# Two ScalarE copies of a graph-layer step turned into DMAs on the load queue, in a graph layer followed by a mixture of experts

## The chip, the core and the metric

The kernel runs on one core of one Trainium2 chip. The metric is the device time of one execution in microseconds (us), lower is better. A time is given as the median of several runs; the profile is that of one more execution.

## The reference, cut to what matters

Eight batches of 1024 nodes with 128 features each pass a graph layer and then a router with two experts out of eight.

```python
def graph_layer(x, adj):                       # x [8, 1024, 128], adj [8, 1024, 1024]
    norm  = (adj.sum(-1) + 1e-6) ** -0.5       # per node
    f_hom = norm * (adj @ (norm * (x @ theta)))
    gate  = sigmoid(x @ W_t + b_t)
    return elu(gate * f_hom + (1 - gate) * (x @ W_h))

def experts(x):                                # 8 experts, hidden 512, the best 2 of each row
    s = x @ Wg.T + bg
    top, at = top_k(s, 2)
    p = softmax(top)
    return sum(p_k * (relu(x @ W1[e_k].T + b1[e_k]) @ W2[e_k].T + b2[e_k]) for k in (0, 1))

x1  = x + graph_layer(layernorm(x), adj)
out = x1 + experts(layernorm(x1))
```

## The kernel before

**Two stages.** The graph stage takes one batch per step, b = 0 to 7; `par` is b % 2 and picks one of two buffers. The expert stage takes 136 tiles of 128 routed rows, in 17 turns of eight tiles. Every engine has its own instruction list; they meet only at semaphores.

**A step of the graph stage.** TensorE (PE) aggregates batch b over the adjacency (L595), projects batch b+1 (L580), turns and routes batch b-1. ScalarE (ACT) evacuates the sums into `z_sb` (`hom_evac`, L767), takes the elu's exponential, writes the normed rows of batch b-1 into `payload[:, par, 0]` (`second_norm`, L778) and evacuates the projections of batch b+1 (L752, L754) after GpSimd has delivered their norms. At the end of the step come the two plain copies: `copy_rows(b-1)` (L786) copies the rows of `payload[:, par, 0]` to `payload[:, par, 1]`, as each row is sent to two experts; `keep(b-1)` (L791) copies the finished x1 of the batch out of `z_sb` into its place in `x1`, over the input rows. Both move 512 KB and take all 128 partitions. VectorE (DVE) finishes x1 (`residual`, L1006 and L1007), takes its mean and variance (`row_stats`, L952 and L955), sums the adjacency's columns (`sums`, L967 for the first quarter, L970 and L971 for the others), picks the two experts and the row's slots (`place_rows`, L1061), and forms the degree (L984). In step b it sums quarter 0 of batch b+2 just ahead of `combine(b, par, 1)` (L994 to L997), quarter 1 behind it, quarters 2 and 3 at the head of step b+1.

**GpSimd (POOL)** issues the scatters: 16 indirect DMAs per batch, of 128 rows each, from `payload` into the tensor `routed` in the chip's main memory (L460). In step b it sends batch b-2: three scatters, then `second_rstd(b-1)` and `second_shift(b-1)` (L440 to L450), three scatters, then `first_norm(b+1)` (L422 to L432), ten scatters. The first scatter of a batch waits for `copied`, the counter of `copy_rows`, and for the slots. The scatters of batches 6 and 7 are spread over the first 56 tiles of the expert stage.

**SyncE (SP)** issues nearly all loads, in one in-order list: for each batch from 2 on the turned input (`load_turned`, L268), the rows (`load_rows`, L261), and four quarters of the adjacency of 1 MB each (`load_adj`, L275), where quarter q waits until PE has used quarter q of the batch two before. Behind the last batch it waits for the expert tables and for the scatters of batches 0 to 4, and issues `load_turn(0)`: per tile 128 routed rows (`rt`, L322) and the tile's weights (`w1`, L323), 16 DMAs in all. Then come the expert bias `b2` (L343), which VectorE waits for ahead of its first expert result (L1256), and the later turns, where the DMAs of a slot wait until ScalarE has scaled that slot's last result (L869).

**The change over of the two stages.** ScalarE's last step has `copy_rows(6)` and `keep(6)` ahead of `hom_evac(7, 1)`. In the expert stage's turn 0 further work on batch 7 stands between the tiles (`beside`): `elu_exp(7)` at tile 0, `keep(7)` at tile 1, `turned_evac(7)` at tile 2 (L718), `second_norm(7)` at tiles 4 to 7, `copy_rows(7)` at tile 8. On TensorE `turn_x1(7)` stands at tile 2 and waits for VectorE's first two expert results.

Of the kernel before, what the change touches and what calls it, by code (L numbers as in the profile page):

```python
# [35 lines left out]
def build(nc, x, x_t, adj_t, weights, b_gate, b_router, w1b_t, w2_t, b2, out):  # L36
    B, _, TD = x.shape
    D = P
# [32 lines left out]
    with ExitStack() as ctx:  # L71
# [135 lines left out]
        x1_kept = sem("x1_kept")  # L207
        picked_ready, ranked = sem("picked_ready"), sem("ranked")
        p_exp_ready = sem("p_exp_ready")
        slots_ready, shift_ready, copied = sem("slots_ready"), sem("shift_ready"), sem("copied")  # L210
# [48 lines left out]
        def _(sp):  # L259
# [18 lines left out]

            load_rows(0, 0)
# [13 lines left out]
            with sp.Fori(1, B // 2) as r:  # L293
                for par in range(2):
                    load_turned(2 * r + par, par)
                    load_rows(2 * r + par, par)
                    load_adj(2 * r + par, par)

# [45 lines left out]
            with sp.Fori(1, FULL_TURNS - 2) as i:  # L344
                load_turn(i)
# [33 lines left out]
        def _(pool):  # L379
# [72 lines left out]
            def scatter(b, par, which, first=False):  # L452

                if first:
                    pool.wait_ge(copied, b + 1)
                    pool.wait_ge(slots_ready, b + 1)
                    held()
                for n in which:
                    k, t = n // T, n % T
                    pool.indirect_dma_start(  # L460
                        routed[:, :], bass.IndirectOffsetOnAxis(ap=slot[:, par, k, t:t + 1], axis=0),
                        payload[:, par, k, t, :], None).then_inc(scattered[par], 16)
# [7 lines left out]
            def step(b, par, prev=2, nxt=True):  # L470

                if prev > 1:
                    scatter(b - 2, par, range(0, 3), first=True)
# [3 lines left out]
                if prev > 1:  # L477
                    scatter(b - 2, par, range(3, 6))
                if nxt:
                    first_norm(b + 1, 1 - par)  # L480
                if prev > 1:
                    scatter(b - 2, par, range(6, K * T))
# [13 lines left out]
            step(2, 0)  # L496
            pad_ids()
            with pool.Fori(1, B // 2 - 1) as i:
                step(2 * i + 1, 1)
                step(2 * i + 2, 0)  # L500
            step(B - 1, 1, nxt=False)
# [12 lines left out]
            def late(n):  # L514

                b = B - 2 + n // (K * T)
                scatter(b, b % 2, range(n % (K * T), n % (K * T) + 1), first=(n % (K * T) == 0))
# [196 lines left out]
        def _(act):  # L714
# [42 lines left out]
            def hom_evac(b, par, h):  # L757

                act.wait_ge(hom_ready, 2 * b + h + 1)
                if h == 0:  # L760

                    if not isinstance(b, int) or b >= 2:
                        act.wait_ge(turned, 2 * (b - 1))
                        act.wait_ge(x1_kept, b - 1)
# [17 lines left out]

            def copy_rows(b, par):

                act.wait_ge(x2n_ready, b + 1)
                act.activation(payload[:, par, 1, :, 0:D], payload[:, par, 0, :, 0:D], ACT.Copy  # L786
                               ).then_inc(copied, 1)

            def keep(b, par):

                act.activation(x1[:, cols(b * TD, TD)], z_sb[:, par, :, :].rearrange("p t d -> p (t d)"), ACT.Copy  # L791
                               ).then_inc(x1_kept, 1)
# [19 lines left out]
            def step(b, par, r, prev=True, nxt=True):  # L812
# [9 lines left out]
                hom_evac(b, par, 0)  # L822
# [74 lines left out]
            def beside(c):  # L897
# [3 lines left out]
                if c == 1:  # L901
                    act.wait_ge(x1_ready, 2 * B)
                    keep(B - 1, 1)
# [6 lines left out]
                if c == 8:  # L910
                    copy_rows(B - 1, 1)
# [14 lines left out]
        def _(dve):  # L926
# [405 lines left out]
            for h in range(2):  # L1332
# [3 lines left out]
                dve.wait_ge(y_last_loaded[h], 16 * K)  # L1336
                link(dve.tensor_tensor(y_in[:, 2, 0, at], y_in[:, 2, 0, at], y_in[:, 2, 1, at], ALU.add))
# [37 lines left out]
```

## Time and profile before

| | us |
|---|---|
| median of 3 runs | 549.18 |
| lowest and highest | 547.56, 549.22 |
| the profiled execution, device time | 548.3 |
| its span, first to last instruction | 546.5 |

The page of the profile gives the busy time of each engine. Timelines give the start and the length of each instruction, and in brackets how long its engine sat idle ahead of it and what ended that. A row with "x4" merges four neighbours, and its length runs from the first to the end of the last. POOL is GpSimd, SPq the DMA issues of SyncE. The graph stage lies between 0 and 249 us, the expert stage behind it.

### The profile page before, as it was taken

How to read it: one execution, taken by the hardware profiler on the slowest of the kernel's cores; microseconds unless marked ns; L12 is line 12 of the kernel's file. 1: busy time of each engine (PE TensorE's matmuls, PEld its weight loads, DVE VectorE, ACT ScalarE, POOL GpSimd, SP SyncE). 2: the span in 40 equal slices, each digit the busy share in tenths (PEclk: the TensorE clock that was granted, in tenths of full speed). 3: DMA queues.
4: the chain of work that ended last, by engine and by line, in shares of the span. 5: the costliest groups of instructions: out<-in, count | busy, mean ns of one | idle time of the engine just before them, and what ended most of it. 6: DMA issues, size and time to landing. Idle time of an engine off the chain costs nothing.

```text
span 546.5 us, 15328 instructions
## 1 busy us (share of the span) xinstructions
PE 483.9 (89%) x3914; PEld 450.2 (82%) x3915; DVE 359.0 (66%) x1277; ACT 329.2 (60%) x1137; POOL 334.6 (61%) x363
## 2 busy tenths in 40 slices
PE   3799999896979899798789999999999999999950
PEld 1497988695868779598778999999999999999950
DVE  2686999593977859677578554544454546767745
ACT  5546878683967778467364655555555655555530
POOL 4111618888787878887576777777645444445540
PEclk9999999897999989898899999999999999999995
DMA  8998375644576641136476878869777788999738
GB/s 339 419 342 322 136 278 171 238 157 184 189 257 202 206 164 35 34 104 217 109 204 170 224 224 228 229 195 275 215 225 207 212 274 283 301 291 314 252 121 336
DMA packets 61479, 121.38 MB, mean 222 GB/s; under 512 B 10240, under 2 KB 29952, under 8 KB 57216
## 3 DMA queue, kind: packets, MB, share of 16 engines
q1 hardware_dynamic: 51696, 99.29, 57.9%
q0 software_dynamic: 8448, 17.45, 8.8%
q10 hardware_dynamic: 1296, 4.19, 1.9%
q8 instruction: 15, 0.25, 0.2%
q14 instruction: 24, 0.20, 0.1%
HBM read 98.21 MB, written 22.69 MB: 221 GB/s over the span
## 4 chain that ended last, share of the span: by engine, by line
PE 50%; POOL 19%; issue 10%; DVE 8%; ACT 6%; DMA 4%; SPq 2%; DVEq 0%; POOLq 0%; ACTq 0%; PEldq 0%
PE bank L677 19%; PE bank L689 18%; POOL routed L460 9%; PE bank L595 7%; POOL rstd L442 3%; PE bank L580 3%; PE bank L667 2%; POOL norm_rstd L429 2%; POOL norm_rstd L422 2%; DMA adj_sb<-expert_out 1%; ACT z_sb L767 1%; DMA expert_out<-adj_sb 1%; DMA adj_sb<-routed 1%; DVE adj_sb L1267 1%; DVE col_sum L970 1%
## 5 line engine op out<-in xcount | busy, mean ns | idle before, releaser
L510 POOL DMA_INDIRECT expert_out<-adj_sb x136 | 131.3, 965 | 93.0 <-ACT adj_sb L869 72.3
L460 POOL DMA_INDIRECT routed<-payload,slot x128 | 135.6, 1059 | 50.3 <-issue 46.1
L677 PE MATMUL bank<-w_sb,adj_sb 128*128 x1088 | 146.4, 278 | 5.3 <-ACT x_t L718 1.9
L689 PE MATMUL bank<-adj_sb 128*128 128x128 f32 x1088 | 145.9, 278 | 1.4 <-ACT adj_sb L865 1.4
L677 PEld LDWEIGHTS bank<-w_sb,adj_sb 128*128 128x128 f32 x1088 | 133.2, 193 | 8.0 <-issue 7.5
L595 PEld LDWEIGHTS bank<-f_hom,adj_sb 128*128 128x128 f32 x1024 | 128.7, 201 | 12.8 <-issue 7.0
L689 PEld LDWEIGHTS bank<-adj_sb 128*128 128x128 f32 x1088 | 134.5, 195 | 1.6 <-ACT z_sb L767 1.6
L595 PE MATMUL bank<-f_hom,adj_sb 128*128 128x128 f32 x1024 | 132.9, 287 | 2.9 <-DVE f_hom L1227 2.9
L869 ACT ACTIVATE adj_sb<-adj_sb 128x128 f32<-128x128 f32 x136 | 54.7, 402 | 117.9 <-DVE adj_sb L1256 115.9
L1267 DVE TENSOR_SCALAR adj_sb<-bank,adj_sb 128x128 f32<-128x128 f32 x272 | 82.8, 346 | 44.3 <-PE bank L689 39.5
L875 ACT ACTIVATE adj_sb<-bank,adj_sb 128x128 f32<-128x128 f32 x272 | 82.7, 354 | 1.4 <-PE bank L689 1.4
L580 PE MATMUL bank<-w_centred_sb,x_t_sb 128*128 128x384 f32 x128 | 59.1, 573 | 25.5 <-ACT het_gate L754 23.1
L1256 DVE TENSOR_TENSOR adj_sb<-bank,adj_sb 128x128 f32<-128x128 f32 x136 | 39.7, 292 | 62.5 <-PE bank L677 53.1
L580 PEld LDWEIGHTS bank<-w_centred_sb,x_t_sb 128*128 128x128 f32 x128 | 23.1, 216 | 42.7 <-ACT het_gate L754 36.0
L752 ACT ACTIVATE f_hom<-bank,norm_x_rstd 128x128 f32<-128x128 f32 x56 | 20.6, 368 | 39.9 <-POOL norm_x_rstd L432 22.0
L865 ACT ACTIVATE adj_sb<-bank 128x128 f32<-128x128 f32 x136 | 37.3, 275 | 3.2 <-PE bank L667 3.2
L667 PE MATMUL bank<-ident,adj_sb 128*128 128x128 f32 x136 | 37.5, 277 | 1.6 <-DMA adj_sb<-routed 1.1
L994 DVE TENSOR_TENSOR z_sb<-z_sb,het_gate 128x512 f32<-128x512 f32 x16 | 11.0, 690 | 33.5 <-ACT z_sb L767 33.4
L970 DVE TENSOR_TENSOR col_sum<-col_sum,adj_sb 128x1024 f32<-128x1024 f32 x24 | 29.3, 1221 | 2.3 <-DMA adj_sb<-in_adj_t 1.3
L754 ACT ACTIVATE het_gate<-bank,norm_rstd 128x256 f32<-128x256 f32 x64 | 30.3, 473 | 0.0
L971 DVE TENSOR_TENSOR col_sum<-col_sum,adj_sb 128x1024 f32<-128x1024 f32 x24 | 29.4, 1225 | 0.8
L778 ACT ACTIVATE payload<-z_sb,shift,rstd 128x128 f32<-128x128 f32 x64 | 25.8, 494 | 3.3 <-POOL shift L450 3.3
(133 smaller groups left out, 522.2 us busy)
## 6 DMA issues: line engine op xcount, KB each, us to landing
adj_sb<-in_w1b_t SPq DMA_DIRECT2D x136, 258.0 KB
adj_sb<-in_adj_t SPq DMA_DIRECT2D x32, 1024.0 KB, 6.3
adj_sb<-routed SPq DMA_DIRECT2D x136, 65.0 KB
adj_sb<-expert_out SPq DMA_DIRECT2D x14, 512.0 KB
x<-in_x SPq DMA_DIRECT2D x8, 512.0 KB, 5.1
x_t_sb<-in_x_t SPq DMA_DIRECT2D x8, 512.0 KB, 3.8
out<-x ACTq DMA_DIRECT2D x7, 512.0 KB, 4.5
expert_out<-adj_sb POOLq DMA_INDIRECT x136
```

The source lines that it names most:

```text
L460: pool.indirect_dma_start(routed[:, :], bass.IndirectOffsetOnAxis(ap=slot[:, par, k, t:t + 1], axis=0), payload[:, par, k, t, :], None).th ...
L510: pool.indirect_dma_start(expert_out[:, :], bass.IndirectOffsetOnAxis(ap=dest[:, s:s + 1], axis=0), y_out[:, s, :], None).then_inc(returne ...
L580: pe.matmul(proj_ps[t % 2][:, 0:GN], x_t_sb[:, par, t * P:(t + 1) * P], w_gnn_sb, start=True, stop=True).then_inc(projected, 1)
L595: m = pe.matmul(hom_ps[h][:, j * P:(j + 1) * P], adj_sb[:, par, at:at + P], f_hom[:, c, :], start=(c == 0 and j == 0), stop=(c == T - 1), ...
L667: pe.transpose(bank[4 + c % 2][:, 0:P], rt[:, s, 0:D], ident[:, :]).then_inc(rt_turned, 1)
L677: m = pe.matmul(bank[6 + (c + 1) % 2][:, 0:D], h_t[:, (c + 1) % 2, j * P:(j + 1) * P], w2_sb[:, cols(col + j * D, D)], start=(j == 0), sto ...
L689: m = pe.matmul(bank[2 * ((c + 1) % 2) + half][:, j * P:(j + 1) * P], w1[:, (c + 1) % R, n * P:(n + 1) * P], rt_t[:, (c + 1) % 2, :], star ...
L865: act.activation(rt_t[:, c % 2, :], bank[4 + c % 2][:, 0:P], ACT.Copy).then_inc(rt_t_ready, 1)
L869: act.activation(y_out[:, (c - 1) % R, :], y_b[:, (c + 1) % 2, :], ACT.Copy, scale=rt[:, (c - 1) % R, D + 1:D + 2]).then_inc(y_scaled, 1)
L875: m = act.activation(h_t[:, (c + 1) % 2, j * P:(j + 1) * P], bank[2 * ((c + 1) % 2)][:, j * P:(j + 1) * P], ACT.Relu, bias=w1[:, (c + 1) % ...
L1256: dve.tensor_tensor(y_b[:, (c + 1) % 2, :], bank[6 + (c + 1) % 2][:, 0:D], b2_sb[:, cols(col, D)], ALU.add).then_inc(y_biased, 1)
L1267: m = dve.tensor_scalar(h_t[:, (c + 1) % 2, n * P:(n + 1) * P], bank[1 + 2 * ((c + 1) % 2)][:, j * P:(j + 1) * P], w1[:, (c + 1) % R, H + ...
```

## The change

ScalarE's two copies of a step are taken away. SyncE issues a DMA within the on-chip memory for each. In its list `keep(b-2)` and `copy_rows(b-2)` stand behind the four adjacency quarters of batch b, so behind them come the loads of batch b+1. `keep` waits for the finished x1, `copy_rows` for the normed rows (`x2n_ready`). Those of batch 6 stand between the last adjacency load and the waits ahead of `load_turn(0)`; `keep(7)` stands behind the load of `b2`, `copy_rows(7)` behind turn 1. GpSimd's first scatter of a batch now waits for the normed rows and the slots, and its ninth, the first of the second choice, for the copy. Each counter becomes a pair, one per buffer, in steps of 16. ScalarE's `hom_evac` and VectorE's additions at the end wait for `keep` by the new counters.

```diff
@@ @block.sync
+            def keep(b, par):
+
+                sp.wait_ge(x1_ready, 2 * (b + 1))
+                sp.dma_start(x1[:, cols(b * TD, TD)], z_sb[:, par, :, :].rearrange("p t d -> p (t d)")
+                             ).then_inc(x1_kept[par], 16)
+
+            def copy_rows(b, par):
+
+                sp.wait_ge(x2n_ready, b + 1)
+                sp.dma_start(payload[:, par, 1, :, 0:D], payload[:, par, 0, :, 0:D]).then_inc(copied[par], 16)
...
                     load_turned(2 * r + par, par)
                     load_rows(2 * r + par, par)
                     load_adj(2 * r + par, par)
+                    keep(2 * (r - 1) + par, par)
+                    copy_rows(2 * (r - 1) + par, par)
+            keep(B - 2, 0)
+            copy_rows(B - 2, 0)
...
             load_turn(0)
             sp.wait_ge(hom_ready, 2 * B)
             sp.dma_start(b2_sb, b2).then_inc(s_bias, 16)
-            with sp.Fori(1, FULL_TURNS - 2) as i:
+            keep(B - 1, 1)
+            load_turn(1)
+            copy_rows(B - 1, 1)
+            with sp.Fori(2, FULL_TURNS - 2) as i:
                 load_turn(i)
@@ @block.gpsimd
-            def scatter(b, par, which, first=False):
-
-                if first:
-                    pool.wait_ge(copied, b + 1)
-                    pool.wait_ge(slots_ready, b + 1)
-                    held()
+            def scatter(b, par, r, which):
+
                 for n in which:
                     k, t = n // T, n % T
+                    if n == 0:
+                        pool.wait_ge(x2n_ready, b + 1)
+                        pool.wait_ge(slots_ready, b + 1)
+                        held()
+                    if n == T:
+                        pool.wait_ge(copied[par], 16 * (r + 1))
+                        held()
@@ @block.scalar
-                        act.wait_ge(x1_kept, b - 1)
+                        act.wait_ge(x1_kept[par], 16 * r)
...
-            def copy_rows(b, par):
-
-                act.wait_ge(x2n_ready, b + 1)
-                act.activation(payload[:, par, 1, :, 0:D], payload[:, par, 0, :, 0:D], ACT.Copy
-                               ).then_inc(copied, 1)
-
-            def keep(b, par):
-
-                act.activation(x1[:, cols(b * TD, TD)], z_sb[:, par, :, :].rearrange("p t d -> p (t d)"), ACT.Copy
-                               ).then_inc(x1_kept, 1)
...
-                else:
-                    copy_rows(b - 1, 1 - par)
-                    keep(b - 1, 1 - par)
-                hom_evac(b, par, 1)
+                hom_evac(b, par, r, 1)
...
-                if prev and nxt:
-                    copy_rows(b - 1, 1 - par)
-                    keep(b - 1, 1 - par)
...
-                if c == 1:
-                    act.wait_ge(x1_ready, 2 * B)
-                    keep(B - 1, 1)
...
-                if c == 8:
-                    copy_rows(B - 1, 1)
@@ @block.vector
                 dve.wait_ge(y_loaded[par], 16 * K * (r + 1))
+                dve.wait_ge(x1_kept[par], 16 * (r + 1))
```

## Rows read from the trace of the kernel before

**Rows 1.** The page's busy times: us, share of the span, instructions.
```profile
PE 483.9 (89%) x3914; PEld 450.2 (82%) x3915; DVE 359.0 (66%) x1277; ACT 329.2 (60%) x1137; POOL 334.6 (61%) x363
```

**Rows 2.** Stretches: length, busy us of each engine, granted PE clock, DMA share, GB/s.
```profile
300.00:400.00 100.00, 99.20 (x886) 98.70 (x885) 49.99 (x209) 56.41 (x208) 73.88 (x78) 1.00 0.80 228
...
251.00:253.00 2.00, 2.00 (x12) 2.00 (x13) 1.93 (x5) 0.87 (x3) 1.39 (x3) 0.58 0.96 373
```

**Rows 3.** Timeline of GpSimd: start, length, line, [idle before <-what ended it].
```profile
79.62 1.22 POOL L460 DMA_INDIRECT routed<-payload,slot  x1 [11.70 <-issue]
...
84.08 0.37 POOL L440 TENSOR_SCALAR rstd<-mean_var 128x8 f32<-128x8 f32 x1
...
92.53 1.68 POOL L422 TENSOR_TENSOR norm_rstd<-deg_sb,minus_half 128x8 f32<-128x8 f32 x1
...
142.75 0.95 POOL L460 DMA_INDIRECT routed<-payload,slot  x1 [1.73 <-ACT payload L786]
...
178.07 0.38 POOL L440 TENSOR_SCALAR rstd<-mean_var 128x8 f32<-128x8 f32 x1
...
208.93 0.39 POOL L440 TENSOR_SCALAR rstd<-mean_var 128x8 f32<-128x8 f32 x1
```

**Rows 4.** Timeline of VectorE in steps 1, 2, 4 and 5.
```profile
70.78 0.17 DVE L1061 CAST slot<-slot_f 128x16 int32<-128x16 f32 x1
...
72.23 1.19 DVE L967 TENSOR_TENSOR col_sum<-adj_sb 128x1024 f32<-128x1024 f32 x1
...
80.46 0.38 DVE L955 BATCH_NORM_AGGREGATE mean_var<-stats 128x2 f32<-128x6 f32 x4
...
89.05 0.17 DVE L984 TENSOR_SCALAR deg_sb<-bank 128x8 f32<-128x8 f32 x1
...
174.46 0.38 DVE L955 BATCH_NORM_AGGREGATE mean_var<-stats 128x2 f32<-128x6 f32 x4
...
191.72 1.19 DVE L967 TENSOR_TENSOR col_sum<-adj_sb 128x1024 f32<-128x1024 f32 x1
...
198.35 0.69 DVE L994 TENSOR_TENSOR z_sb<-z_sb,het_gate 128x512 f32<-128x512 f32 x1 [5.45 <-ACT z_sb L767]
```

**Rows 5.** Timeline of ScalarE, the normed rows of steps 1 and 5.
```profile
63.42 3.19 ACT L778 ACTIVATE payload<-z_sb,shift,rstd 128x128 f32<-128x128 f32 x8
...
182.82 3.20 ACT L778 ACTIVATE payload<-z_sb,shift,rstd 128x128 f32<-128x128 f32 x8
```

**Rows 6.** Timeline of SyncE's DMA issues, two batches' adjacency quarters.
```profile
62.18 10.56 SPq L275 DMA_DIRECT2D adj_sb<-in_adj_t  x4
...
181.59 15.98 SPq L275 DMA_DIRECT2D adj_sb<-in_adj_t  x4
```

**Rows 7.** DMA queue 1 (packets, MB, share), and issues: KB each, us to landing.
```profile
q1 hardware_dynamic: 51696, 99.29, 57.9%
...
adj_sb<-in_b SPq DMA_DIRECT2D x1, 512.0 KB, 5.2
```

**Rows 8.** Change over: ScalarE's timeline from 243 to 261 us.
```profile
243.17 3.19 ACT L778 ACTIVATE payload<-z_sb,shift,rstd 128x128 f32<-128x128 f32 x8 [2.62 <-POOL shift L450]
...
258.38 1.06 ACT L791 ACTIVATE x<-z_sb 128x1024 f32<-128x1024 f32 x1
```

**Rows 9.** Change over: SyncE's first issue of turn 0, and b2.
```profile
239.71 0.33 SPq L322 DMA_DIRECT2D adj_sb<-routed  x1
...
248.92 0.34 SPq L343 DMA_DIRECT2D adj_sb<-in_b  x1
```

**Rows 10.** Change over: VectorE's first expert result, and TensorE behind it.
```profile
249.10 0.41 PE L667 MATMUL bank<-ident,adj_sb 128*128 128x128 f32 x2 [0.30 <-PE bank L595]
...
257.24 0.29 DVE L1256 TENSOR_TENSOR adj_sb<-bank,adj_sb 128x128 f32<-128x128 f32 x1 [0.31 <-issue]
...
261.62 2.07 PE L677 MATMUL bank<-w_sb,adj_sb 128*128 x8 [1.92 <-ACT x_t L718]
```

More of the change, by code:

```diff
@@ L206, in build @@
         gated, scores_ready, gaps_ready = sem("gated"), sem("scores_ready"), sem("gaps_ready")
-        x1_kept = sem("x1_kept")
+        x1_kept = [sem(f"x1_kept{i}") for i in range(2)]
         picked_ready, ranked = sem("picked_ready"), sem("ranked")
         p_exp_ready = sem("p_exp_ready")
-        slots_ready, shift_ready, copied = sem("slots_ready"), sem("shift_ready"), sem("copied")
+        slots_ready, shift_ready = sem("slots_ready"), sem("shift_ready")
+        copied = [sem(f"copied{i}") for i in range(2)]
         scattered = [sem(f"scattered{i}") for i in range(2)]
@@ L468, in pad_ids, with step @@
                           base=K * TOK, channel_multiplier=1).then_inc(pads_ready, 1)
-            def step(b, par, prev=2, nxt=True):
+            def step(b, par, r=0, prev=2, nxt=True):
                 if prev > 1:
-                    scatter(b - 2, par, range(0, 3), first=True)
+                    scatter(b - 2, par, r - 1, range(0, 3))
                 if prev:
@@ L477, in step @@
                 if prev > 1:
-                    scatter(b - 2, par, range(3, 6))
+                    scatter(b - 2, par, r - 1, range(3, 6))
                 if nxt:
@@ L481, in step @@
                 if prev > 1:
-                    scatter(b - 2, par, range(6, K * T))
+                    scatter(b - 2, par, r - 1, range(6, K * T))
             pool.sem_clear(pool_chain)
@@ L495, in _ @@
             step(1, 1, prev=1)
-            step(2, 0)
+            step(2, 0, 1)
             pad_ids()
             with pool.Fori(1, B // 2 - 1) as i:
-                step(2 * i + 1, 1)
-                step(2 * i + 2, 0)
-            step(B - 1, 1, nxt=False)
+                step(2 * i + 1, 1, i)
+                step(2 * i + 2, 0, i + 1)
+            step(B - 1, 1, B // 2 - 1, nxt=False)
             second_rstd(B - 1)
@@ L516, in late @@
                 b = B - 2 + n // (K * T)
-                scatter(b, b % 2, range(n % (K * T), n % (K * T) + 1), first=(n % (K * T) == 0))
+                scatter(b, b % 2, b // 2, range(n % (K * T), n % (K * T) + 1))
             LATE_TURNS = FULL_TURNS - 2
@@ L755, in project_evac, with hom_evac @@
                                    scale=norm_rstd[:, par, 1, t:t + 1]).then_inc(proj_read, 1)
-            def hom_evac(b, par, h):
+            def hom_evac(b, par, r, h):
                 act.wait_ge(hom_ready, 2 * b + h + 1)
@@ L821, in step @@
                 gate(b, par)
-                hom_evac(b, par, 0)
+                hom_evac(b, par, r, 0)
                 if nxt:
@@ L1336, in _ @@
                 dve.wait_ge(y_last_loaded[h], 16 * K)
+                dve.wait_ge(x1_kept[1], 16 * B // 2)
                 link(dve.tensor_tensor(y_in[:, 2, 0, at], y_in[:, 2, 0, at], y_in[:, 2, 1, at], ALU.add))
```

## The prediction, made before the changed kernel was run

> **What bounds the kernel now.** I read the page's busy times first: TensorE is busy for 89% of the span, ScalarE, which loses the copies, for 60% [rows 1]. An engine's share says little here, because the stages have different limits, so the stretches come next. From 300 us on TensorE is busy for 99.2 of 100 us [rows 2]. What happens ahead of 300 us shifts that part, and hardly anything within it can shorten it. The question is therefore when the expert stage gets going.
>
> In the graph stage the timeline of GpSimd is the one to read. From its first scatter at 79.62 to the change over it has hardly an idle moment: it starts the same instruction of two following steps at 178.07 and 208.93, 30.9 us apart [rows 3], and 16 scatters and two norm chains fill that. The others wait for it. VectorE's variance, which GpSimd needs at 178.07, is there at 174.46 + 0.38 = 174.84 [rows 3, 4]: a slack of 3.2 us. So the steps run at GpSimd's pace, and a microsecond taken off ScalarE inside a step is worth nothing by itself. Only two waits of GpSimd hang on ScalarE's copy: 1.73 us at 142.75 (named by the row), and the 11.70 us ahead of 79.62, where `copy_rows(0)` was the last thing in ScalarE's step 1 [rows 3].
>
> **Part 1, ScalarE's copies removed.** Sixteen copies of 1.05 us, 16.8 us of ScalarE, of which nearly all lie beside GpSimd's longer step. On the path are: the wait at 142.75, of which 0.3 us is the usual gap between scatters, so -1.4; in the last step the two copies ahead of `hom_evac(7, 1)`, worth at most 0.5, since TensorE's sums are only ready about 0.5 us before ScalarE gets to them (TensorE goes over to the expert stage at 249.10 [rows 10]); and `keep(7)` at 258.38, 0.95 of pace [rows 8], which stands just ahead of the evacuation that TensorE waits for at 261.62 [rows 10]: -0.95. `copy_rows(7)` at tile 8 lies beside TensorE's work: 0.
>
> **Part 2, GpSimd may start earlier.** The slots of batch 0 are there at 70.95 and its normed rows at 63.42 + 3.19 = 66.61 [rows 4, 5], so the first three scatters can go at 71 instead of 79.62. The next instruction in its list needs the variance of batch 1, at 80.46 + 0.38 = 80.84, and stood at 84.08 [rows 3, 4]. If nothing else moved, GpSimd's whole chain would come 3.1 us earlier; the next thing, `first_norm(3)` at 92.53, needs the degree at 89.22 [rows 3, 4], so the slack just allows it. But something else moves.
>
> **Part 3, what is queued behind SyncE's new waits.** `copy_rows(b-2)` holds SyncE until the normed rows are written, and behind it stand the turned input, the rows and the adjacency of batch b+1. The adjacency is the tight one. Batch 3's first quarter was issued at 62.18 [rows 6]; now SyncE is free of the wait at 66.6, issues the copy, the turned input and the rows (about 0.5 us each), and the quarter at 68.3. Ahead of its 1 MB on the same queue are then three transfers of 0.5 MB. The plain ones, 2 MB in all, need 5.4 us at the 373 GB/s of a saturated stretch [rows 2]. The copy consists of 1024 pieces of 512 bytes, a shape that no row shows alone. Bounds: 1.4 us at the same rate; 6.3 us at the mean time of a packet of this queue, 57.9% of 16 x 546.5 us over 51,696 packets = 98 ns, by 64 packets per DMA engine [rows 1, 7]. I take 3, since the mean packet has 1.9 KB and these have 0.5. With about 1.5 us from the first issue at 66.8 to the first byte, an estimate, the quarter lands at 66.8 + 1.5 + 5.4 + 3 = 76.7 (75.1 to 80). VectorE wants it at 72.23 [rows 4], so its list, `combine(1, 1)`, x1 and variance of batch 1 among it, stands for 4.4 us, and the variance comes at 85.2 instead of 80.84. GpSimd then takes it up at 85.3, where it stood at 84.08: not 3.1 earlier, but 1.2 later (-0.2 to +4).
>
> In the later steps the same transfers start at the end of the normed rows. In step 5 that is 182.82 + 3.20 = 186.0, the quarter lands some 10.1 us later at 196.1, VectorE would want it at 191.72, and its next work waits for ScalarE until 198.35 anyhow [rows 4, 5]: the 1.2 us sum ends at 197.3, covered by 1 us, and behind that by GpSimd's slack of 3.2 us. The quarters used to go at 181.59 [rows 6]. If the cover is gone, each step pays. GpSimd's one more wait per batch is met long before, and its gaps with and without a wait are both 0.30 us: 0. Over the graph stage: +1.2 - 1.4 = -0.2.
>
> A page of the Trainium skill, DMA: Bandwidth & Descriptors (section Specifications), puts the smallest piece at full rate at 512 bytes; by that the copy would be at the low bound and each of the two landings some 1.6 us earlier, an estimate from that page. The same page (section Anatomy of one DMA) says that a DMA engine waits on no semaphore, the issuing engine does so ahead of the issue. With that the trace agrees, as the quarters go only when TensorE has used the buffer; it speaks against a late wait in a list with early loads.
>
> **Part 4, the change over.** This carries the sum. SyncE issued turn 0 from 239.71 and `b2` at 248.92 [rows 9], while TensorE still aggregated. Now `copy_rows(6)` stands ahead, and its rows are finished at 243.17 + 3.19 = 246.36 [rows 8], 246.2 with the shift above. Then come the copy's issue (0.5) and the reading of 16 table entries (1.3, an estimate from the time between the waits and the first issue), so turn 0 starts at 248.0 to 248.2, 8.4 us later than before. Two things are late. The first tile's rows land about 251 and its weights about 252, where TensorE was ready at 249.10 [rows 10]; this costs 1 to 3 us alone, but lies beside the second. `b2` is issued 9.2 us behind the first tile's rows, less 0.8 for one long issue, so at 256.4 to 257.4, and lands 5.2 us later [rows 7] at about 262, 261 if less is queued ahead. VectorE's first expert result waits for it. It stood at 257.24 [rows 10], now at 262.2 or so: +5.0 (+3.5 to +6.5). Everything behind it in VectorE's list, ScalarE's scaling, and TensorE's `turn_x1(7)` go along. Part 1 gives back 0.95 of it. TensorE stands for some 5 us then; here its clock was already granted at 0.58 of full, near the lower level of 1.2 GHz, in the stretch behind an idle time [rows 2], and a longer one may cost 0.5 more. `keep(7)` and `copy_rows(7)` in the later list are met at once. The waits for `x1_kept` at the end: 0.
>
> **The sum.** -0.2 + 5.0 - 0.95 + 0.5 = +4.4 us. The profiled execution took 548.3 (span 546.5), which gives 552.7; the median of the runs shown, 549.18, is 0.9 above it, which gives 553.6. I say 553.2.
>
> **Rivals.** (a) *The change over is covered.* If `b2` landed by 257.2, by a quick queue or because the work on batch 7 is what VectorE waits for anyhow, there remain -0.2 - 0.5 - 0.95: 547.5 to 549. Against it: 16 issues at 0.5 us can't be pushed together. 547.5 to 550.8, chance 0.13. (b) *Faster.* The copies land at their low bound and the early quarter in time for VectorE, so GpSimd's chain comes 3.1 us earlier in step 2 and 1.4 in step 4, and the late turn 0 costs no more than 2: 548.3 - 4.5 - 0.95 + 2 = 545. For it: the 11.70 us idle is real. Against it: SyncE can't issue the quarter before 68.3, and 72.23 is near. Chance 0.11. (c) *Each step pays.* Small pieces cost the upper bound, so the quarter lands 3 us later in all steps, VectorE's sum ends 2 us behind ScalarE's evacuation, and more behind the next quarters; where that passes the slack of 3.2 us the steps stretch, by about 1 us in five steps, with 3 more in step 1: 560. Chance 0.12. (d) The forecast, 550.8 to 556.5: 0.64.
>
> **How the numbers follow.** The likeliest is (d), 553.2. Leaving out (b), a third of (a) and the far end of (c) gives 549 to 558.5. A measurement of this kernel tells 0.3%, 1.65 us, from no change: faster 0.11, same 0.13, slower 0.76.
>
> **What would show it.** SyncE's `rt` L322 first at about 248, `b2` at about 257, VectorE's L1256 first at about 262 and idle ahead of it for some 4 us with a DMA as the cause. In step 1, VectorE's L967 at about 76 to 77 behind a wait for the adjacency. GpSimd's first scatter near 71, its L440 of batch 1 near 85, no wait for ScalarE later on, and the same distance of 30.9 us. TensorE's stretch from 300 us on unchanged. The prediction is wrong if L967 comes at 72 (then the early start counts), or if the first L1256 comes before 258.

## The result, and the profile after

The changed kernel takes 562.93 us (median of 4 runs, 559.49 to 567.41) against 548.37 us for the kernel before, timed beside it: a ratio of 1.0281, 95% interval 1.0238 to 1.0324, so 14.6 us slower. The forecast was 553.2 us, with 549 to 558.5 as the range. The sign was right, the size was missed by a factor of three. The profiled execution took 567.41 us (span 565.7), against 548.3 (span 546.5) before; it is the slowest of the four, so its rows show some 4.5 us more than the median.

The page of the kernel after, first lines; they answer to [rows 1]:

```profile
span 565.7 us, 15384 instructions
...
PE 496.9 (88%) x3914; PEld 463.4 (82%) x3915; DVE 358.9 (63%) x1277; ACT 315.7 (56%) x1121; POOL 337.1 (60%) x363
```

ScalarE has 16 instructions and 13.5 us fewer. TensorE has the same 3914 matmuls, and they are busy for 13 us longer, part of them at a lower granted clock. The stretches of the kernel after say where (length, busy time of each engine, then the granted clock, the DMA share and GB/s):

```profile
70.00:86.00 16.00, 12.09 (x82) 9.95 (x81) 9.87 (x25) 8.12 (x27) 3.15 (x3) 0.96 0.91 347
86.00:104.00 18.00, 18.00 (x85) 17.70 (x84) 12.29 (x49) 11.34 (x41) 12.54 (x11) 0.50 0.42 140
...
262.00:275.00 13.00, 7.51 (x53) 7.35 (x54) 4.99 (x19) 4.54 (x15) 4.98 (x6) 0.77 0.82 287
275.00:290.00 15.00, 14.34 (x70) 13.94 (x70) 7.78 (x58) 5.05 (x16) 6.80 (x9) 0.52 0.33 86
290.00:300.00 10.00, 10.00 (x102) 9.88 (x101) 6.46 (x32) 7.78 (x28) 7.02 (x8) 1.00 0.72 182
```

Two stretches of some 18 and 15 us stand at about half clock, the 1.2 GHz level. Both follow an idle time of TensorE, 3.49 us in step 2 and 4.70 at the change over. From 300 us on the two kernels keep their distance: the wait for a tile's rows that stood at 369.74 before stands at 388.25, 18.5 us later, and the spans differ by 19.2.

SyncE's timeline of the kernel after; it answers to [rows 6] (quarter at 62.18) and [rows 9] (turn 0 at 239.71, `b2` at 248.92):

```profile
66.99 0.66 SPq L289 DMA_DIRECT2D payload<-payload  x1
67.94 0.42 SPq L269 DMA_DIRECT2D x_t_sb<-in_x_t  x1
68.56 0.95 SPq L262 DMA_DIRECT2D x<-in_x  x1
69.80 3.31 SPq L276 DMA_DIRECT2D adj_sb<-in_adj_t  x4
...
254.95 0.62 SPq L289 DMA_DIRECT2D payload<-payload  x1
258.56 0.33 SPq L338 DMA_DIRECT2D adj_sb<-routed  x1
...
266.71 0.42 SPq L359 DMA_DIRECT2D adj_sb<-in_b  x1
```

The copy stands first in both places, with the loads behind it. On GpSimd's timeline (after; against [rows 3]) the first scatter comes 7.3 us earlier, and what follows comes later than before, the last row by 7.7:

```profile
72.30 1.22 POOL L482 DMA_INDIRECT routed<-payload,slot  x1 [4.02 <-issue]
...
86.96 1.00 POOL L459 TENSOR_SCALAR rstd<-mean_var 128x8 f32<-128x8 f32 x1 [10.91 <-DVE mean_var L955]
...
100.23 1.67 POOL L441 TENSOR_TENSOR norm_rstd<-deg_sb,minus_half 128x8 f32<-128x8 f32 x1 [3.21 <-DVE deg_sb L984]
```

VectorE's timeline (after; against [rows 4, 10]) has two new waits, for the first quarter of the adjacency (L967) and for `b2` (L1256). In between, the degree (L984) waits for TensorE, which ran at half clock then:

```profile
78.32 1.23 DVE L967 TENSOR_TENSOR col_sum<-adj_sb 128x1024 f32<-128x1024 f32 x1 [5.64 <-DMA adj_sb<-in_adj_t]
...
86.37 0.38 DVE L955 BATCH_NORM_AGGREGATE mean_var<-stats 128x2 f32<-128x6 f32 x4
...
99.97 0.17 DVE L984 TENSOR_SCALAR deg_sb<-bank 128x8 f32<-128x8 f32 x1 [5.08 <-PE bank L588]
...
273.52 0.29 DVE L1256 TENSOR_TENSOR adj_sb<-bank,adj_sb 128x128 f32<-128x128 f32 x1 [4.30 <-issue]
```

The last row is the first expert result: 16.3 us later than before. The row itself names nothing that ended its wait; the view of the load of `b2` (after, L359) puts the wait down to that load:

```profile
who waited for it (us, times):
  DVE adj_sb L1256: 4.3, 1
```

TensorE at the change over (after; against [rows 10]). The first and the last row are the ranks of batch 6 and of batch 7, which serve as marks below:

```profile
255.81 0.19 PE L575 MATMUL bank<-picked,before 128*128 128x64 bf16 x1
...
261.64 0.30 PE L689 MATMUL bank<-ident,adj_sb 128*128 128x128 f32 x1 [4.29 <-DMA adj_sb<-routed]
...
274.80 1.94 PE L559 MATMUL bank<-ident,z_sb 128*128 128x128 f32 x8 [4.70 <-issue]
...
292.54 0.19 PE L575 MATMUL bank<-picked,before 128*128 128x64 bf16 x1
```

These marks take the change over by itself, wherever the graph stage ended. "To b2" is from the ranks of batch 6 to VectorE's first expert result, "whole" is from the ranks of batch 6 to those of batch 7, each from the profiled execution's timelines. The time is the median of the runs:

| kernel | ranks of batch 6, us | to b2 | whole | time, us |
|---|---|---|---|---|
| before | 247.25 | 9.99 | 27.23 | 547.8 to 548.4 |
| after | 255.81 | 17.71 | 36.73 | 562.93 |
| e1, turn 0 ahead | 253.16 | 9.07 | 23.91 | 550.48 |
| e2, quarters ahead | 243.51 | 17.88 | 36.45 | 554.04 |
| e3, both | 241.84 | 9.97 | 24.70 | 541.55 |
| e5, e3 with the wait alone | 241.50 | 17.28 | 36.12 | 552.62 |
| e6, e2 with its own b2 | 242.73 | 15.52 | 30.26 | 546.60 |
| e7b, e2 with TensorE filled | 243.30 | 18.84 | 33.48 | 553.42 |
| e10, after with TensorE filled | 248.80 | 18.55 | 33.95 | 558.92 |
| e11, after with its own b2 | 249.56 | 13.66 | 28.25 | 554.04 |

The first column shows what the marks leave out. The changed kernel and e11 differ in their graph stages by the early load of `b2` alone, and yet the ranks of batch 6 come at 255.81 in the one and at 249.56 in the other. What the rows show as different is the clock of 85 to 105 us, after and then e11:

```profile
85.00:105.00 20.00, 19.62 (x88) 19.02 (x89) 14.11 (x54) 11.59 (x43) 13.37 (x12) 0.50 0.42 147
```

```profile
85.00:105.00 20.00, 18.08 (x131) 16.39 (x130) 16.17 (x66) 13.44 (x47) 16.39 (x15) 0.85 0.49 173
```

By these rows some 6 of the 19.2 us between the spans came with the lower clock in the graph stage, in which this execution differs from others of the same graph stage.

### The profile page after: what moved, and what is told of

Read it like the earlier page. It is cut to its first block, busy times and chain, and to the rows that moved or that the text cites. A ratio compares the mean times of both kernels' runs of the same rounds, so it can differ in the third digit from the quotient of the medians.

```text
span 565.7 us, 15384 instructions
## 1 busy us (share of the span) xinstructions
PE 496.9 (88%) x3914; PEld 463.4 (82%) x3915; DVE 358.9 (63%) x1277; ACT 315.7 (56%) x1121; POOL 337.1 (60%) x363
## 4 chain that ended last, share of the span: by engine, by line
PE 55%; POOL 11%; issue 10%; DMA 8%; DVE 7%; ACT 5%; SPq 3%; DVEq 0%; POOLq 0%; ACTq 0%; PEldq 0%
PE bank L699 19%; PE bank L711 19%; PE bank L617 9%; POOL routed L482 5%; DMA adj_sb<-in_adj_t 3%; PE bank L602 3%; PE bank L689 3%; POOL rstd L461 2%; DMA adj_sb<-routed 2%; POOL norm_rstd L448 1%; PE bank L567 1%; DMA adj_sb<-expert_out 1%; PE bank L588 1%; ACT unused L761 1%; DMA expert_out<-adj_sb 1%
## 5 line engine op out<-in xcount | busy, mean ns | idle before, releaser
L617 PEld LDWEIGHTS bank<-f_hom,adj_sb 128*128 128x128 f32 x1024 | 133.8, 208 | 12.4 <-issue 6.6
L617 PE MATMUL bank<-f_hom,adj_sb 128*128 128x128 f32 x1024 | 138.0, 294 | 2.9 <-DVE f_hom L1227 2.9
L1256 DVE TENSOR_TENSOR adj_sb<-bank,adj_sb 128x128 f32<-128x128 f32 x136 | 39.6, 291 | 66.8 <-PE bank L699 48.0
L689 PEld LDWEIGHTS bank<-ident,adj_sb 128*128 128x128 f32 x136 | 20.0, 147 | 7.2 <-issue 4.4
```

What stands on the lines that cost most here:

```text
L617: m = pe.matmul(hom_ps[h][:, j * P:(j + 1) * P], adj_sb[:, par, at:at + P], f_hom[:, c, :], start=(c == 0 and j == 0), stop=(c == T - 1), ...
L689: pe.transpose(bank[4 + c % 2][:, 0:P], rt[:, s, 0:D], ident[:, :]).then_inc(rt_turned, 1)
L1256: dve.tensor_tensor(y_b[:, (c + 1) % 2, :], bank[6 + (c + 1) % 2][:, 0:D], b2_sb[:, cols(col, D)], ALU.add).then_inc(y_biased, 1)
```

## The experiments

The theory after the result was the forecast's own mechanism at a larger size: the copies cost by the place of their waits in SyncE's list (Part 3 and Part 4). The rival was that the copies' traffic stands in the way of the loads; a second one came up with the half clock seen above. Each experiment has 4 to 10 runs, which spread over 1 to 8 us, so differences of medians below 2 to 3 us are called open where the runs of the two kernels overlap. The kernel before, beside the experiments, had medians of 547.81 to 548.02 us.

**e1, turn 0 and b2 ahead of the last waits.** The changed kernel, with `keep(6)` and `copy_rows(6)` moved behind `b2`.

```diff
@@ @block.sync
-            keep(B - 2, 0)
-            copy_rows(B - 2, 0)
...
             sp.dma_start(b2_sb, b2).then_inc(s_bias, 16)
+            keep(B - 2, 0)
+            copy_rows(B - 2, 0)
             keep(B - 1, 1)
```

> The changed kernel, but keep(6) and copy_rows(6) stand behind turn 0 and b2 in SyncE's list; the graph stage is as in the changed kernel. Theory A, that the cost is what stands behind SyncE's two late waits: the change over's part goes (VectorE's first expert result lost 7.7 us there against the graph stage's 8.6, and 1.9 more went behind it), the graph stage's part stays: about 554 us, first row load of turn 0 near 248, first L1256 within 1 us of the end of VectorE's work on batch 7. Theory B, that the cost is the copies' traffic on the DMA engines, which is the same here: 561 to 564.

Measured: 550.48 us, ratio to before 1.0052 (1.0032 to 1.0072). The cost of the change over goes, as theory A says, but it is larger than expected: the time is 3.5 us below the 554 us.

**e2, the adjacency ahead of the copy.** The changed kernel, with the copy of a batch behind two quarters of the next adjacency and `keep` behind the other two; the change over as in the changed kernel.

```diff
-            with sp.Fori(1, B // 2) as r:
-                for par in range(2):
-                    load_turned(2 * r + par, par)
-                    load_rows(2 * r + par, par)
-                    load_adj(2 * r + par, par)
-                    keep(2 * (r - 1) + par, par)
-                    copy_rows(2 * (r - 1) + par, par)
+            for b in range(2, B):
+                par = b % 2
+                load_turned(b, par)
+                load_rows(b, par)
+                load_adj(b, par, range(0, 2))
+                if b >= 3:
+                    copy_rows(b - 3, 1 - par)
+                load_adj(b, par, range(2, QT))
+                keep(b - 2, par)
+            copy_rows(B - 3, 1)
```

> The changed kernel, but copy_rows of a batch stands between the second and the third adjacency quarter of the batch three later (two loads of the next batch go ahead of it), and the loop is written out; the change over is as in the changed kernel. Theory A: the first quarter of batch 3 is issued near 62 again, VectorE doesn't stand for it, GpSimd's rstd of batch 1 comes near 81, and TensorE's long stretch at the lower clock (85 to 105 us) is gone; the change over still costs its 9 us: 551 to 554. Theory B: the same bytes are moved, 560 or more. Theory C, that the lower clock falls at random: the mean clock stays near 0.93.

Measured: 554.04 us, ratio 1.0102 (1.0071 to 1.0134).

**e3, both moves:** the changed kernel with e2's order in the steps and e1's at the change over.

```diff
+                load_adj(b, par, range(0, 2))
+                if b >= 3:
+                    copy_rows(b - 3, 1 - par)
+                load_adj(b, par, range(2, QT))
+                keep(b - 2, par)
...
             sp.dma_start(b2_sb, b2).then_inc(s_bias, 16)
+            keep(B - 2, 0)
+            copy_rows(B - 2, 0)
```

> Both of the two moves together; the copies are still DMAs on SyncE's list. Theory A: nothing is late any more, and GpSimd's early start (3.1 us), its wait at 142.75 (1.4) and ScalarE's copies at the change over (1.4) come off the 548.4 of the kernel before: 542 to 545. Theory B, traffic: 555 or more.

Measured: 541.55 us, ratio 0.9896 (0.9869 to 0.9923): 6.4 us faster than the kernel before, with every copy a DMA. GpSimd's and SyncE's timelines of e3:

```profile
81.29 1.00 POOL L462 TENSOR_SCALAR rstd<-mean_var 128x8 f32<-128x8 f32 x1 [5.26 <-DVE mean_var L958]
...
91.36 1.68 POOL L444 TENSOR_TENSOR norm_rstd<-deg_sb,minus_half 128x8 f32<-128x8 f32 x1
```

```profile
234.71 0.35 SPq L339 DMA_DIRECT2D adj_sb<-routed  x1
...
243.52 0.34 SPq L360 DMA_DIRECT2D adj_sb<-in_b  x1
...
244.49 0.63 SPq L289 DMA_DIRECT2D payload<-payload  x1
```

The four medians separate two costs: the late adjacency is e1 - e3 = 8.9 us, the late turn 0 and `b2` are e2 - e3 = 12.5 us, in sum 21.4, and after - e3 is 562.93 - 541.55 = 21.4. That they add up to the tenth is luck, as the changed kernel's four runs lie in two pairs, 559.49 and 560.81, 565.06 and 567.41, with the median in the gap; that they add up within some 4 us is shown. What is left without both, e3 against before, is the gain that Parts 1 and 2 had at 1.4 + 3.1 + 0.95 = 5.45; it measured 6.4.

**e4, the early start of GpSimd alone.** The kernel before, ScalarE's copies kept; the first scatter of a batch waits for the normed rows and the slots, and only the ninth for the copy.

```diff
@@ @block.gpsimd
-                if first:
-                    pool.wait_ge(copied, b + 1)
-                    pool.wait_ge(slots_ready, b + 1)
-                    held()
...
+                    if n == 0:
+                        pool.wait_ge(x2n_ready, b + 1)
+                        pool.wait_ge(slots_ready, b + 1)
+                        held()
+                    if n == T:
+                        pool.wait_ge(copied, b + 1)
+                        held()
```

> The kernel before, ScalarE's copies in place, with only GpSimd's waits changed: the first scatter waits for the normed rows and the slots, the ninth for the copy. If the early start of GpSimd is worth what its timeline says (3.1 us in step 2, 1.4 in step 4): 543.5 to 545. If the steps are set by something that the timeline hides: 548.

Measured: 543.45 us, ratio 0.9906 (0.9874 to 0.9938): -4.5 us, the sum of Part 2's 3.1 and the 1.4 of the wait at 142.75. Most of e3's gain thus doesn't depend on which engine copies. What the copies leaving ScalarE are worth is open: e3 - e4 is -1.9 us, but the runs overlap (540.34 to 547.4 and 540.89 to 545.55).

**e5, the wait without the traffic.** e3 with one wait put back ahead of turn 0.

```diff
+            sp.wait_ge(x2n_ready, B - 1)
...
             load_turn(0)
```

> e3_both_first (541.55 us) with one wait put back: SP waits for x2n_ready of batch 6 ahead of turn 0's first loads, and issues the copy itself only after b2. No byte moves at another place than in e3. Theory A (the cost of the change over is SP's wait, with the loads behind it): the whole distance between e2 and e3 comes back, 552.5 to 554.5 us, TensorE's first transpose of the expert stage 4 us or more late. Theory B (the copies' bytes stand in the way of turn 0's loads): at most the delay of issue without traffic, 542 to 546 us.

Measured: 552.62 us, ratio 1.0113 (1.0059 to 1.0167). SyncE's first rows of turn 0 and its `b2`, and VectorE's first expert result:

```profile
242.28 0.35 SPq L340 DMA_DIRECT2D adj_sb<-routed  x1
...
250.47 0.42 SPq L361 DMA_DIRECT2D adj_sb<-in_b  x1
```

```profile
258.78 0.29 DVE L1260 TENSOR_TENSOR adj_sb<-bank,adj_sb 128x128 f32<-128x128 f32 x1 [5.04 <-issue]
```

A wait alone brings back 11.1 of the 12.5 us. No byte of the copy is ahead of the loads here. The rival of the traffic is left with e2 - e5 = 1.4 us at this place, no more than the runs spread (552.62 to 555.84 and 552.02 to 555.58), and the copy's own issue, which e5 moves away too, would account for it: turn 0 starts 1.7 us behind the end of the rows in e5 (242.28 - 240.61) and 3.6 us in e2 (246.26 - 242.62). The rows that the copy waits for, in e5 and in e2, and turn 0's first load in e2:

```profile
237.42 3.19 ACT L804 ACTIVATE payload<-z_sb,shift,rstd 128x128 f32<-128x128 f32 x8 [2.62 <-POOL shift L473]
```

```profile
239.43 3.19 ACT L803 ACTIVATE payload<-z_sb,shift,rstd 128x128 f32<-128x128 f32 x8 [2.62 <-POOL shift L472]
```

```profile
246.26 0.35 SPq L341 DMA_DIRECT2D adj_sb<-routed  x1
```

My expectation missed one detail: TensorE's first tile was late by waits of 1.25, 1.45 and 1.76 us rather than one of 4, and the time came back all the same. That fits `b2` as the later of the two costs ("lies beside the second"); e6 takes them apart. A sentence of the Trainium skill, DMA: Bandwidth & Descriptors (Anatomy of one DMA), which says that the wait is the issuing engine's and not the DMA engine's, stood behind the forecast. e5 agrees: SyncE stands at its wait, and everything behind it in its list is late, at 11.1 us.

**e6, b2 out of the list.** e2 with `b2` in a buffer of its own, loaded at the start.

```diff
-        b2_sb = in_adj(1, NE * D)
+        b2_sb = sb("b2_own", [P, NE * D])
...
             sp.dma_start(w2_sb[:, :], w2_t).then_inc(s_wexp, 16)
+            sp.dma_start(b2_sb[:, :], b2).then_inc(s_bias, 16)
...
-            sp.dma_start(b2_sb, b2).then_inc(s_bias, 16)
```

> e2_quarters_first (554.04 us) with b2 in a buffer of its own, loaded at the start, so that only turn 0's eight first loads come late. Theory A as I hold it (both idles of TensorE at the change over count, the second, 3.2 us ahead of the transposes of batch 7's rows, hangs on b2): 548 to 551 us, the second idle under 1 us. Rival (turn 0's late loads carry all, b2 would have been hidden behind them): 553 to 554.5 us.

Measured: 546.60 us, ratio 0.9982 (0.9954 to 1.0009), a larger gain than expected. Of the 12.5 us, `b2`'s lateness carries e2 - e6 = 7.4, and turn 0's lateness by itself e6 - e3 = 5.1. TensorE's transposes of batch 7's rows, in e2 and then in e6:

```profile
262.66 1.22 PE L562 MATMUL bank<-ident,z_sb 128*128 128x128 f32 x8 [3.16 <-issue]
```

```profile
259.52 1.07 PE L562 MATMUL bank<-ident,z_sb 128*128 128x128 f32 x8
```

**e7b, TensorE kept busy at the change over.** e2, with 40 transposes in each of the two idle times; nobody reads them.

```diff
@@ @block.tensor
             pe.wait_ge(s_wexp, 16)
+            def fill(n):
+                for _ in range(n):
+                    pe.transpose(bank[5][:, 0:P], ident[:, :], ident[:, :])
+            fill(40)
...
                     pe.wait_ge(slots_ready, B - 1)
+                    fill(40)
                     pe.wait_ge(y_biased, 2)
```

> e2_quarters_first (554.04 us) with 40 transposes of TensorE that nobody reads in each of its two idles at the change over (into a bank that is free there); every wait and every DMA as in e2. Theory C (part of the 12.5 us of the change over is TensorE at its lower level after an idle): the granted clock of 250 to 300 goes from about 0.8 to over 0.9 and the time falls to 548 to 551 us, though the transposes are work on top. Rival (all of it is late landings, the clock is no cause): 554 to 556 us.

Measured: 553.42 us, ratio 1.0094 (1.0061 to 1.0126), seven runs of 550.0 to 554.4. One stretch behind `b2`, in e2 and then in e7b:

```profile
262.00:280.00 18.00, 16.62 (x94) 16.24 (x95) 10.10 (x69) 7.52 (x26) 8.60 (x11) 0.62 0.39 98
```

```profile
262.00:280.00 18.00, 14.09 (x129) 13.22 (x130) 12.76 (x81) 10.23 (x35) 10.17 (x13) 1.00 0.45 123
```

The clock did what the theory wanted, 1.00 instead of 0.62, and the whole change over fell from 36.45 to 33.48 us in the profiled executions; the median fell by 0.6 us only. Both my expectations missed. The clock has a part in the cost, whose size the medians leave open (the runs of e2 and e7b overlap), but it is not the bulk. TensorE still had nothing to do but the added transposes while `b2` was missing.

**e8, TensorE kept busy in step 2.** e1, with 26 transposes ahead of the wait for the second half of batch 1's rows.

```diff
@@ turn_x1
                 for h in range(2):
+                    if isinstance(b, int) and b == 1 and h == 1:
+                        for _ in range(26):
+                            pe.transpose(to[h][:, 0:P], ident[:, :], ident[:, :])
                     pe.wait_ge(x1_ready, 2 * b + h + 1)
```

> e1_turn0_first (550.48 us; late quarter of the adjacency, change over as before) with 26 transposes that nobody reads in TensorE's idle of 3.1 us at 80 to 84 us, ahead of the transposes of batch 1's rows. Theory C (the late quarter costs 8.9 us instead of 4.3 since TensorE runs at half rate for up to 20 us after that idle): 544.5 to 547.5 us, granted clock of 85:105 over 0.9 instead of 0.55. Rival (the quarter's lateness itself is 8.9 us): 550 to 552 us.

Measured: 549.26 us, ratio 1.0034 (1.0009 to 1.0058), only 1.2 us below e1, between the two ranges expected and next to the rival's. The same stretch in the profiled execution of e1 and of e8:

```profile
85.00:105.00 20.00, 20.00 (x108) 19.04 (x107) 12.90 (x45) 12.12 (x45) 14.91 (x13) 0.55 0.50 178
```

```profile
85.00:105.00 20.00, 18.22 (x140) 16.33 (x140) 16.54 (x66) 14.05 (x49) 16.12 (x14) 0.91 0.48 171
```

I had read the profiled execution of e1 as typical, and it was not: of its ten runs two had a mean clock of 0.944 (551.99 and 553.43 us), the other eight 0.956 to 0.963 (548.99 to 551.21). The late adjacency costs 549.26 - 541.55 = 7.7 us even with the clock kept up. GpSimd's timeline of e8 shows its main part, 5.3 us at the variance of batch 1 against e3. It also shows how the low clock reaches GpSimd: the norm at 96.64 doesn't wait here, where in the changed kernel it waited 3.21 us for the degree (100.23):

```profile
86.57 1.00 POOL L459 TENSOR_SCALAR rstd<-mean_var 128x8 f32<-128x8 f32 x1 [10.38 <-DVE mean_var L958]
...
96.64 1.68 POOL L441 TENSOR_TENSOR norm_rstd<-deg_sb,minus_half 128x8 f32<-128x8 f32 x1
```

**e9 and e12, which step pays for the late adjacency.** e3, in e9 with the copies of batches 1 to 4 ahead of the next loads again, in e12 with the copy of batch 0 alone ahead.

```diff
                 par = b % 2
+                late = b >= 3 and b > 3
+                if late:
+                    copy_rows(b - 3, 1 - par)
                 load_turned(b, par)
                 load_rows(b, par)
                 load_adj(b, par, range(0, 2))
-                if b >= 3:
+                if b >= 3 and not late:
                     copy_rows(b - 3, 1 - par)
```

That is e9; e12 has `b == 3` in the place of `b > 3`.

> e3_both_first (541.55 us; change over as before, copies after two quarters of the adjacency) with the copies of batches 1 to 4 put ahead of the next batch's loads again; only the copy of batch 0 in step 1 stays behind two quarters of batch 3. Theory D (the forecast's Part 3: the queue's wait costs in step 1 alone, at GpSimd's first idle; later steps have room): 541 to 543.5 us. Rival (c of the forecast: each step pays, for instance the 8 us from e3 to e1 are 5.3 in step 1 and the rest later): 544 to 549 us.

> The complement of e9: in e3_both_first (541.55 us) the copy of batch 0 alone goes ahead of batch 3's loads, the others stay behind two quarters. Theory D (step 1 carries it all): 548.5 to 551 us. Rival (each step pays): 545 to 548 us, since the 5.3 us of step 1's late variance remain.

Measured: e9 542.74 us, ratio 0.9936 (0.9905 to 0.9967); e12 547.76 us, ratio 1.0009 (0.9978 to 1.0039). Step 1 alone costs 6.2 us (e12 - e3). The later ones alone cost 1.2 (e9 - e3), which the spread of the runs doesn't tell from nothing, and behind a late step 1 they cost e1 - e12 = 2.7. e9 falls into the range of theory D, that step 1 carries it all, but e12 into that of its rival, that each step pays: step 1 carries most of the 8.9 us and not all. GpSimd takes up the variance of batch 1 at 81.03 in e9 and at 85.99 in e12, these two rows:

```profile
81.03 1.00 POOL L465 TENSOR_SCALAR rstd<-mean_var 128x8 f32<-128x8 f32 x1 [5.26 <-DVE mean_var L961]
```

```profile
85.99 1.00 POOL L465 TENSOR_SCALAR rstd<-mean_var 128x8 f32<-128x8 f32 x1 [10.23 <-DVE mean_var L961]
```

**e10, the changed kernel with TensorE kept busy** in step 2 as in e8 and at the change over as in e7b.

```diff
+                        for _ in range(26):
+                            pe.transpose(to[h][:, 0:P], ident[:, :], ident[:, :])
...
+            fill(40)
...
+                    fill(40)
```

> The changed kernel (562.93 us) with 26 transposes in TensorE's idle of step 2 and 40 in each of its two idles at the change over, nobody reads them; all waits and DMAs as they are. If TensorE's lower level costs as much as e7b and e8 showed (0.6 and 1.2 us in the medians): 560 to 562 us. If the stretches at the lower level are the missing 10 us (the theory that e7b and e8 speak against): 551 to 557 us.

Measured: 558.92 us (557.98 to 559.23), ratio 1.0212 (1.016 to 1.0265): 4.0 us less than the changed kernel, between the two theories. With the changed kernel's runs in two pairs, the 4.0 is itself uncertain by some 4 us. The changed kernel's four runs had clocks of 0.928, 0.929, 0.946 and 0.947 at 567.41, 565.06, 559.49 and 560.81 us; with the fillers all four stood at 0.956 to 0.964.

**e11, the changed kernel with b2 in a buffer of its own**, as in e6.

```diff
-        b2_sb = in_adj(1, NE * D)
+        b2_sb = sb("b2_own", [P, NE * D])
...
+            sp.dma_start(b2_sb[:, :], b2).then_inc(s_bias, 16)
```

> The changed kernel with b2 in a buffer of its own, loaded at the start. In e6 against e2 this gave 7.4 us. If the change over's terms add up whatever happened ahead of it: 554 to 557 us. If the late b2 is hidden behind the other late work here: 560 to 563 us.

Measured: 554.04 us, ratio 1.0126 (1.0074 to 1.0179): 8.9 us less than the changed kernel. The 7.4 us from e6 hold in the changed kernel too, within the spread of its runs.

## Why the prediction was wrong in size

Against the kernel before beside the experiments the changed kernel is 15.0 us slower (562.93 - 547.97). The terms, as forecast and as measured:

| term | forecast | measured | by |
|---|---|---|---|
| Parts 1 and 2, with the loads left in time | -5.45 | -6.4 | e3 - before |
| Part 3, adjacency behind the copy | +4.3 (from -3.1 to +1.2) | +8.9 | e1 - e3 |
| Part 4, turn 0 and b2 behind the copy, clock with it | +5.5 | +12.5 | e2 - e3 |
| sum | +4.4 | +15.0 | |

The step that failed is Part 4, the forecast's largest term, at +5.5 where 12.5 was measured, and with it Part 3, at +4.3 where 8.9 was measured. The mechanism of both, loads behind a late wait in SyncE's list, was right; their sizes were not.

**Parts 1 and 2** held in their sum: e4 has the 4.5 us that were worked out for the early start of GpSimd and the wait at 142.75. The shares are partly luck. GpSimd takes up the variance of batch 1 2.8 us earlier in e3 than before (81.29 against 84.08), as forecast, but that of batch 2 only 1.6 us earlier (114.13 against 115.72), and that of batch 3 4.1 (143.21 against 147.31): step 2 keeps half of its 3.1, and what follows gives 2.5 and not 1.4.

**Part 3 was mis-sized.** The mechanism is there, row by row: SyncE stands until the normed rows are written, VectorE's L967 waits for the quarter, and GpSimd for the variance. The first quarter was issued at 69.80 instead of 68.3, since the issues of the copy, the turned input and the rows have starts 0.6 to 1.2 us apart and not 0.5. L967 came at 78.32 instead of 76.7, and the variance was taken up at 86.96 instead of 85.3. These are rows of the slowest execution; in e12, whose SyncE is free of the wait at 66.70, L967 comes at 77.06 and the variance is taken up at 85.99, 0.7 us later than forecast and 4.7 behind e3. So the lateness of the variance itself was nearly right, 4.7 where the forecast had 4.3, and e12's 6.2 us have 1.5 more in them that arise behind it and that no run places; the clock of 85 to 105 us was 0.86 in e12 and 1.00 in e3. One path that the forecast held at nothing is the degree: "the slack just allows it", but where the clock fell in step 2 the degree came at 99.97, and GpSimd stood for it for 3.21 us. The transfer itself was too dear in the forecast: the copy lands 4.0 us after its issue, the one in 4 KB pieces (`x<-z_sb`) 3.3 us, these lines of the page of after:

```profile
x<-z_sb SPq DMA_DIRECT2D x8, 512.0 KB, 3.3
payload<-payload SPq DMA_DIRECT2D x8, 512.0 KB, 4.0
```

As far as the two places can be compared, the 512-byte pieces cost 0.7 us more and not the 1.6 that lay between my 3 and the low bound of 1.4. The low bound, and with it the page DMA: Bandwidth & Descriptors (Specifications) of the Trainium skill that the forecast weighed, was the better guide, and yet the quarter came later than forecast. The other part of the miss is the sentence "covered by 1 us, and behind that by GpSimd's slack": the later steps cost 1.2 to 2.7 us, a piece of rival (c). VectorE's waits at one line, in the table of waits of after from 60 to 300 us (us in total, times, longest):

```profile
DVE col_sum L967 <- DMA adj_sb<-in_adj_t: 21.0, 4, 7.5
```

A wait there costs nothing by itself: the forecast had one of 4.4 us in step 5, and covered. In step 5 that is what came: behind a wait of 3.70 us the sum ends, and VectorE's next work still waits 0.90 us for ScalarE. The cover failed in step 4, where the wait was longest and GpSimd, behind it, stood for the variance. VectorE's and then GpSimd's row of after:

```profile
175.99 1.23 DVE L967 TENSOR_TENSOR col_sum<-adj_sb 128x1024 f32<-128x1024 f32 x1 [7.54 <-DMA adj_sb<-in_adj_t]
```

```profile
184.63 1.01 POOL L459 TENSOR_SCALAR rstd<-mean_var 128x8 f32<-128x8 f32 x1 [0.81 <-DVE mean_var L955]
```

**Part 4 was mis-sized most,** in three of its numbers and one judgement. From the copy's issue to turn 0's first load it had 0.5 + 1.3 = 1.8 us; measured are 258.56 - 254.95 = 3.6. By e5, where turn 0 starts 1.7 us behind the rows with no copy issued in between, the 1.3 for the reading was near and the 0.5 for the issue was short. From `b2`'s issue to the first expert result it had 5.2, the landing of [rows 7] and nothing behind it; measured are 273.52 - 266.71 = 6.8, of which the landing is 5.8 and 1.0 comes behind it, and in e5 8.3 (258.78 - 250.47), with a landing of 6.8. The landing in the DMA view of after:

```profile
adj_sb<-in_b SPq DMA_DIRECT2D x1, 512.0 KB, 5.8
```

And the wait itself was set against turn 0's old moment: the copy's rows are finished 246.36 - 239.71 = 6.65 us behind it in the kernel before, but in the kernel whose steps run earlier it is 242.64 (the copy's issue in e2) - 234.71 (turn 0 in e3) = 7.9 us. These three make 1.8 + 1.6 + 1.3 = 4.7 us; the first expert result came 261.39 (e2) - 251.81 (e3) = 9.6 us later, where the forecast had 5.0. In the marks it is less, 7.9, since e2's ranks of batch 6 are 1.7 us late themselves. The judgement is that the first tiles' lateness costs "1 to 3 us alone, but lies beside the second": alone it costs 5.1 us (e6 - e3), and `b2` comes on top of it with 7.4.

Behind `b2` the forecast had 0.5 us for the clock. In the marks, the part from the first expert result to the ranks of batch 7 is 14.7 us in e3 (24.70 - 9.97), 18.6 in e2 (36.45 - 17.88) and 14.6 in e7b (33.48 - 18.84): in that profiled pair the clock is 3.9 us of the late change over. The medians give less, 0.6 us from e2 to e7b, and 4.0 for both places together from the changed kernel to e10. The size of the clock's part stays open between these; e7b's own fillers may delay something, and its runs spread by 4.4 us. In the profiled pair it is more than the 0.5 of the forecast. What is shown is that it is not the bulk: with the clock at 1.00, e7b is still 11.9 us above e3.

The rivals: (a) and (b) didn't come about, L967 and L1256 both came late. (c), each step pays, came about in small, 1.2 to 2.7 us. Its 560 us were nearest, but it had the surplus in the graph stage, where the change over had the larger part of it. None of the four gave 563 us, since none had more than 5.0 us for the late turn 0 and `b2` together, and 0.5 for the clock.

## What to carry to other kernels

An in-order issuing list is a resource with its own critical path: before a transfer that waits for a late result goes into it, list every load behind it with the moment at which it went out until now, and measure the new moment against where the improved kernel would want it. The same DMAs in the same list, put behind the loads that others wait for, made this kernel 1.0% faster instead of 2.8% slower (e3). Most of that gain needs no DMA: splitting GpSimd's wait in two gave 0.9% with ScalarE's copies in place (e4). And a load that depends on nothing, as `b2` with a buffer of its own, belongs ahead of all waits: where the list was late, that alone was worth 7.4 to 8.9 us.

## What the runs showed that I had not expected

TensorE at the 1.2 GHz level for long although busy: in the changed kernel's stretch of 86 to 104 us it was busy 18.00 of 18.00 us at a granted clock of 0.50, behind an idle time of 3.49 us ahead of its transposes (L559 at 85.38). The kernel before had 0.91 over 85 to 105. A page of the Trainium skill, TensorE: Matmul & The Clock Gate (Part 1), tells that the gate is closed by default and activity opens it; here the clock stayed at the lower level through 18 us of activity. It doesn't do so in each execution: by the mean clock of the runs, two of four of the changed kernel and two of ten of e1 stand apart, and e11's profiled execution, behind an idle time of 2.81 us, had 0.85 over 85 to 105. A profiled execution is one draw of it.

GpSimd's norm instructions behind a wait for the variance: its L459 and L462 took 1.00 us at 86.96 and 81.29, where the same instruction took 0.37 at 84.08 in [rows 3]. An idle time of 0.81 us ahead of it was enough (1.01 at 184.63). Of the 2.8 us by which e3 had it earlier 1.6 were gone at the next norm (91.36 against 92.53). No run looked into the cause.
